# Moving a GpSimd queue's scattered row sends to just behind the numbering they need

## The chip, the cores and the metric

The program runs on one core of one Trainium2 chip. The metric is the time of one execution on the device in microseconds (us), the median of the runs shown; lower is better.

## The reference, cut to what is computed

x has 16 batches of 256 rows of 512 numbers; ctx has the same shape. Four residual layers follow each other, the first three inside a batch, the fourth across all batches:

```python
x = x + xattn_ref(layernorm(x), ctx, ...)        # latent attention: 4 x 128 latent rows, softmax, a norm over all, relu, out_w
x = x + ffn_lora(layernorm(x), ...)              # base_w and the two best of 8 low-rank experts
x = x + multi_head(layernorm(x), ctx, ctx)       # 8 heads over 512 columns, 32 rows each
x = x + moe(layernorm(x), router, gate, up, down)

def moe(xf):                                     # all 16 * 256 = 4096 rows
    E, TOPK, CAP = 64, 8, 256 per expert (what is beyond it is dropped)
    topw, topi = top_k(softmax(xf @ router), 8); topw /= sum(topw)
    xe[e, pos] = xf[tok]                         # rows of expert e, numbered in order of tokens
    y = (silu(xe @ gate) * (xe @ up)) @ down     # 64 experts, 512 -> 192 -> 512
    out[tok] += y[e, pos] * topw
```

## The kernel before, in words

The first three layers run as one software pipeline over the 16 batches. Its clock is the *key chunk*: a batch has 8 heads with 4 chunks of 128 keys, so 32 chunks, and chunk n of all 512 stands at order n. `schedule()` (L87 to L117) makes a list of events with an order number for each engine and sorts it; each engine's program then goes through its own list. At order n stand, on TensorE, the scores of key chunk n (L686), on ScalarE its exponentials `p_t` (L956), and around them, at offsets from a batch's start that the tables L47 to L84 give, everything else:

- `TENSOR`, `SCALAR`, `VECTOR`, `GPSIMD`, `SYNC` (L47 to L61) place the *preparation* of a batch (layers one and two, and the stacks of keys and queries of layer three), begun 64 orders before its own chunks.
- `TENSOR_OUT`, `SCALAR_OUT`, `VECTOR_OUT`, `GPSIMD_OUT`, `SYNC_OUT` (L63 to L69) place the *dispatch* of a batch, counted from the end of its chunks: the norm of its rows, the router's product (`route`, L739), the softmax and the eight best (`peak`, `top0` to `top2`), the numbering of the slots (`place0` to `place2`, with L750 to L753 on TensorE, the last step being `slot_i`, L1290), and the writing of the normed rows with their number and weights into `rows` (`rows0`, `rows1`, L1231).

GpSimd has little arithmetic in the pipeline. In each batch it raises several variances to the power -1/2 (`norm_rstd`, L1371 and L1373; `lat_rstd`, L1414 and L1416, for the latent layer), adds the two layers' results to x (L1409), and in two groups of four it adds the weights of two chunks (`add_weights`, L1435 to L1443: `p_sum`, orders 5 to 8 and 21 to 24 of a batch) so that TensorE has fewer sums to make (L713).

Beside that it *sends*: 16 indirect DMAs a batch (2 halves of 128 rows x 8 chosen experts, L1454), each of which writes 128 rows of 577 numbers from `rows` in SBUF to the slots in DRAM that `slot_i` names:

```python
    elif what == "send":
        k, n = divmod(place, TOPK)
        w.wait_ge(slots_ok, b + 1)
        w.wait_ge(slots_filled, 16 * (NEXP + 1))
        e.indirect_dma_start(out=slots_dram, in_=rows[b % 2][:, k, :], ...).then_inc(sent[b % 2], 16)
```

`slots_ok` is raised by L1290 on VectorE. The slots were filled with a default before (L484, on SyncE, `slots_filled`). `rows` has two buffers: VectorE's L1231 of batch b waits until the sends of batch b-2 have landed (`sent`). After the pipeline comes the last dispatch, and then the expert stage: 64 experts, each beginning with a load of its slots (`x_slots`), which waits for all sends of all batches; TensorE's first product there is L784.

Of the kernel before, what the change touches and what calls it, by code (L numbers as in the profile page):

```python
# [32 lines left out]
class Count:  # L33
# [5 lines left out]
    def up(self, by=1):  # L39
# [25 lines left out]
SCALAR_OUT = {"x0": 38.25, "x1": 40.25, "exp": 42.5}  # L65
VECTOR_OUT = {"stats0": 10.25, "stats1": 12.75, "rows0": 16.5, "rows1": 17.75, "peak": 42.25, "top0": 43.75,
              "top1": 43.75, "top2": 43.75, "place0": 44.5, "place1": 44.5, "place2": 46.5}
GPSIMD_OUT = {"rstd": 14.25, "send": 63}
SYNC_OUT = {"out": 10}  # L69

TENSOR_TAIL = {"sums0": -4, "sums2": -3.5, "sums1": 0.25}
# [15 lines left out]
def schedule(dims, prepare, tail, maxima, dispatch, core):  # L87

    B, HALF, NHEAD, C = dims["B"], dims["HALF"], dims["NHEAD"], dims["T"] // P
    H4 = NHEAD // HALF
    QUAD, SLOTS = C * H4, NHEAD * C
    AHEAD = LEAD * H4
    out = []
    if "fill" in core:
        late = dims["NEXP"] - FIRST_FILLS
        out += [(prepare["k0"] - PREPARE, 0, ("fill", n)) for n in range(FIRST_FILLS)]
        out += [(FILL_FROM + n * FILL_SLOTS / late - PREPARE, 0, ("fill", FIRST_FILLS + n)) for n in range(late)]
    for n in range(B * SLOTS):  # L100
        if "key" in core:
            out.append((n, 0, ("key", n)))
        if "score" in core:
            out.append((n - AHEAD, 1, ("score", n)))
        if "add" in core and n // H4 % C == 1:
            out.append((n + 1, 2, ("add", n)))
        if "weighted" in core and n % H4 == 0:
            out.append((n + WEIGHTED, 2, ("pv", n // H4)))
    for quad in range(B * HALF):
        out += [(QUAD * (quad + 1) - AHEAD - 1 + o, 3, ("tail", quad, what)) for what, o in maxima.items()]  # L110
        out += [(QUAD * (quad + 1) + o, 3, ("tail", quad, what)) for what, o in tail.items()]
    for b in range(B):
        out += [(SLOTS * b - PREPARE + o, 4, ("prep", b, what)) for what, o in prepare.items()]
        for what, o in dispatch.items():
            for n in range(HALF * dims["TOPK"] if what == "send" else 1):
                out.append((SLOTS * (b + 1) + o + n, 5, ("disp", b, what, n)))
    return [(at, ev) for at, _, ev in sorted(out, key=lambda x: x[:2])]  # L117


# [20 lines left out]
def build(nc, a, out, slots_dram, dims):  # L140
# [21 lines left out]
    BC = NHEAD * C  # L162

    tensor_order = schedule(dims, TENSOR, TENSOR_TAIL, TENSOR_MAX, TENSOR_OUT, ("key", "score", "weighted"))
    scalar_order = schedule(dims, SCALAR, SCALAR_TAIL, SCALAR_MAX, SCALAR_OUT, ("key",))
    vector_order = schedule(dims, VECTOR, VECTOR_TAIL, VECTOR_MAX, VECTOR_OUT, ("score",))
    gpsimd_order = schedule(dims, GPSIMD, {}, {}, GPSIMD_OUT, ("add",))
    sync_order = schedule(dims, SYNC, {}, SYNC_MAX, SYNC_OUT, ("fill",))
# [1386 lines left out]
```

## Time and profile before

| | |
|---|---|
| median of 3 runs | 1741.16 us (1738.98 to 1742.28) |
| span of the profiled execution, first to last instruction | 1799.6 us |
| own time of the profiled execution | not among the times given; the span is the lower bound |
| TensorE busy | 1593.1 us, 89% of the span |
| VectorE, ScalarE, GpSimd busy | 66%, 54%, 53% |
| mean granted clock of TensorE | 0.945 |

The stages in the profiled execution: up to about 90 us the loads fill the pipeline; from there to 1131 us the batches run; up to 1200 us the last dispatch runs with TensorE nearly idle; then the experts run to the end. "PE" is TensorE, "DVE" VectorE, "ACT" ScalarE, "POOL" GpSimd, "SP" SyncE. A row of the trace gives the start in us, the busy time in us, the engine, the line and the tiles, and in brackets the idle time before it with what ended it.

### The profile page before, as it was taken

Reading aid. Unit: us, or ns where it says so; the run is one execution under the profiler, and the core shown is the slowest. Engines: PE = TensorE matmul, PEld = TensorE weight load, DVE = VectorE, ACT = ScalarE, POOL = GpSimd, SP = SyncE. Lnnn points to the kernel's source line nnn. Section 1 sums busy time; section 2 is a strip of 40 time slices with the busy share of each in tenths; the row PEclk is TensorE's granted clock in tenths of the full one; section 3 lists DMA queues with packets and bytes.
Section 4 is the critical chain, followed back from the end, with each engine's and each line's share of the span. In section 5 each row is a group of like instructions: output and inputs, shape, how many; then the busy total and the mean of one; then the engine's idle time right before and its main releaser. Section 6 shows DMA issues by size and latency. Waiting matters only on the chain.

```text
span 1799.6 us, 25136 instructions
## 1 busy us (share of the span) xinstructions
PE 1593.1 (89%) x8144; PEld 1022.0 (57%) x8144; DVE 1191.2 (66%) x2674; ACT 971.3 (54%) x1938; POOL 953.5 (53%) x889
## 2 busy tenths in 40 slices
PE   5799999989999999999999988329998999999995
PEld 2444454444454454444444443229987888888884
DVE  2477778767767877877877865217765767666652
ACT  3345665655655665665665635115554555555552
POOL 4122326455464455455455446556666666666665
PEclk8889999999999999999999989659999999999997
DMA  9957654363363363352342230059999999999995
GB/s 330 303 150 254 229 144 129 121 187 112 124 210 110 116 193 103 101 168 84 89 136 65 58 99 23 21 182 245 253 255 245 254 258 247 255 250 268 245 237 82
DMA packets 148337, 311.91 MB, mean 173 GB/s; under 512 B 27674, under 2 KB 37786, under 8 KB 148208
## 3 DMA queue, kind: packets, MB, share of 16 engines
q1 hardware_dynamic: 109296, 238.89, 42.8%
q0 software_dynamic: 38912, 71.43, 18.1%
q8 instruction: 65, 1.06, 0.2%
q14 instruction: 64, 0.52, 0.1%
HBM read 141.25 MB, written 155.91 MB: 165 GB/s over the span
## 4 chain that ended last, share of the span: by engine, by line
PE 46%; DMA 20%; issue 12%; DVE 10%; another core or an unknown queue 3%; SPq 3%; ACT 3%; POOL 2%; DVEq 1%; POOLq 0%; ACTq 0%
DMA out_rows<-y_slots,row_ids 18%; PE bank L686 7%; PE bank L698 6%; PE bank L677 5%; PE bank L655 3%; PE bank L720 3%; PE bank L600 2%; DVE max_col L1192 2%; SPq L484 2%; PE bank L613 2%; PE bank L606 2%; PE bank L628 2%; POOL out_rows L1501 2%; PE bank L739 1%
## 5 line engine op out<-in xcount | busy, mean ns | idle before, releaser
L1192 DVE TENSOR_REDUCE max_col<-bank 128x1 f32<-128x512 f32 x512 | 340.2, 682 | 148.8 <-PE bank L677 142.0
L956 ACT ACTIVATE p_t<-bank 128x512 f32<-128x512 f32 x512 | 294.3, 596 | 206.7 <-PE bank L686 183.3
L1501 POOL DMA_INDIRECT out_rows<-y_slots,row_ids x128 | 222.6, 1739 | 203.3 <-DMA out_rows<-y_slots,row_ids 160.9
L1454 POOL DMA_INDIRECT slot_rows<-row,slot_i x256 | 255.0, 996 | 77.6 <-issue 76.9
L686 PE MATMUL bank<-q_stack,k_stack 98*128 98x512 f32 x512 | 277.1, 544 | 4.9 <-ACT p_t L956 4.1
L1442 POOL TENSOR_TENSOR p_sum<-p_t 128x512 f32<-128x512 f32 x128 | 168.3, 1320 | 195.9 <-ACT p_t L956 194.0
L677 PE MATMUL bank<-k_stack,q_stack 96*128 96x512 f32 x512 | 212.9, 417 | 4.6 <-DVE max_col L1192 4.3
L686 PEld LDWEIGHTS bank<-q_stack,k_stack 98*128 98x128 f32 x512 | 97.6, 192 | 191.4 <-issue 163.3
L1491 POOL TENSOR_TENSOR down_lo<-down,down_hi 96x1024 fp32r<-96x1024 f32 x64 | 188.4, 2944 | 15.3 <-DVE down_hi L1350 15.3
L1319 DVE TENSOR_TENSOR x_slots_t_lo<-bank,x_slots_t_hi 128x512 fp32r<-128x512 f32 x128 | 88.3, 690 | 160.6 <-ACT x_slots_t_hi L1008 160.6
L795 PE MATMUL bank<-gate_up_hi,x_slots_t_hi 128*128 128x384 f32 x512 | 186.1, 364 | 0.6 <-DVE x_slots_t_lo L1319 0.5
L796 PE MATMUL bank<-gate_up_lo,x_slots_t_hi 128*128 128x384 f32 x512 | 174.6, 341 | 0.0
L797 PE MATMUL bank<-gate_up_hi,x_slots_t_lo 128*128 128x384 f32 x512 | 174.5, 341 | 0.0
L1028 ACT ACTIVATE y_slots<-bank,x_slots 128x512 f32<-128x512 f32 x128 | 88.1, 688 | 128.3 <-PE bank L819 125.3
L1340 DVE TENSOR_TENSOR gate_up_lo<-gate_up,gate_up_hi 128x768 fp32r<-128x768 f32 x128 | 142.7, 1116 | 7.2 <-issue 7.2
L698 PE MATMUL bank<-p_t,v_t 128*32 128x512 f32 x1024 | 140.7, 622 | 0.2 <-DVE head_sb L1208 0.2
L784 PE MATMUL bank<-ident,x_slots 128*128 128x128 f32 x512 | 80.7, 281 | 66.1 <-DMA x_slots<-slot_rows 65.8
L655 PE MATMUL bank<-base_w,x_t 128*128 128x512 f32 x256 | 129.8, 620 | 0.0
L677 PEld LDWEIGHTS bank<-k_stack,q_stack 96*128 96x128 f32 x512 | 99.0, 194 | 53.0 <-issue 29.3
L1371 POOL TENSOR_SCALAR row_rstd<-row_mv 128x2 f32<-128x2 f32 x48 | 10.9, 228 | 199.3 <-DVE row_mv L1078 199.3
L784 PEld LDWEIGHTS bank<-ident,x_slots 128*128 128x128 f32 x512 | 62.9, 143 | 91.1 <-DMA x_slots<-slot_rows 40.0
L1038 ACT CAST gate_up_hi<-gate_up 128x768 fp32r<-128x768 f32 x128 | 105.4, 824 | 13.4 <-DMA down<-in_down 13.4
(178 smaller groups left out, 3246.5 us busy)
## 6 DMA issues: line engine op xcount, KB each, us to landing
gate_up<-in_gate_up SPq DMA_DIRECT2D x64, 768.0 KB
slot_rows<-row SPq DMA_DIRECT2D x64, 577.0 KB, 8.0
x_slots<-slot_rows SPq DMA_DIRECT2D x64, 577.0 KB
k_stack<-prob SPq DMA_DIRECT2D x192, 128.0 KB, 3.8
down<-in_down SPq DMA_DIRECT2D x64, 384.0 KB
q_stack<-x_t SPq DMA_DIRECT2D x128, 128.0 KB
x<-in_x SPq DMA_DIRECT2D x16, 512.0 KB, 3.6
ctx<-in_ctx SPq DMA_DIRECT2D x16, 512.0 KB, 4.5
```

The costliest lines, as they stand in the source:

```text
L655: e.matmul(bank[:, :], x_t[:, k, c, :], base_w[:, c, :], start=c == 0, stop=False)
L677: e.matmul(psum[2 + n % 2][:, :], q_st[b % 2][0:SK, head, c * P:(c + 1) * P], k_st[b % 2][0:SK, head, :], start=True, stop=True).then_inc( ...
L686: e.matmul(psum[n % 2][:, :], k_st[b % 2][0:SKM, head, j * P:(j + 1) * P], q_st[b % 2][0:SKM, head, :], start=True, stop=True).then_inc(fu ...
L698: m = e.matmul(psum[4][h * DQ:(h + 1) * DQ, :], v_t[b % 2][:, j, head + h, :], p_t[step % 2][:, h, :], start=j == 0, stop=j == C - 1)
L795: e.matmul(bk[:, 0:2 * INNER], xt_hi[u % 3][:, c, :], gu_hi[nw][:, c, :], start=c == 0, stop=False)
L796: e.matmul(bk[:, 0:2 * INNER], xt_hi[u % 3][:, c, :], gu_lo[nw][:, c, :], start=False, stop=False)
L797: m = e.matmul(bk[:, 0:2 * INNER], xt_lo[u % 3][:, c, :], gu_hi[nw][:, c, :], start=False, stop=c == C - 1)
L956: e.activation(p_t[step % 2][:, h, :], psum[n % 2][:, :], ACT.Exp, scale=SCALE).then_inc(free[n % 2], 1)
L1192: e.tensor_reduce(max_col[quad % 2][:, h, c:c + 1], psum[2 + n % 2][:, :], X, ALU.max, negate=True).then_inc(free[2 + n % 2], 1)
L1454: e.indirect_dma_start(out=slots_dram, in_=rows[b % 2][:, k, :], in_offset=None, out_offset=bass.IndirectOffsetOnAxis(ap=slot_i[b % 2][:, ...
L1491: e.tensor_tensor(dn_lo[nw][:, :, :], dn[i][:, :, :], dn_hi[nw][:, :, :].bitcast(F32), ALU.subtract).then_inc(dn_lo_ok, 1)
L1501: e.indirect_dma_start(out=out, out_offset=bass.IndirectOffsetOnAxis(ap=row_ids[e_ % NI][:, q, :].bitcast(U32), axis=0), in_=ye[e_ % NY][: ...
```

## The change

It moves the 16 sends of every batch in GpSimd's order and touches nothing else.

```diff
-GPSIMD_OUT = {"rstd": 14.25, "send": 63}
+GPSIMD_OUT = {"rstd": 14.25, "send": 47}
+SENDS = (1, 1.6, 2.2, 2.8, 3.4, 4, 4.6, 5.2, 10.1, 10.7, 11.3, 11.9, 12.5, 13.1, 14.1, 14.7)
...
         for what, o in dispatch.items():
-            for n in range(HALF * dims["TOPK"] if what == "send" else 1):
-                out.append((SLOTS * (b + 1) + o + n, 5, ("disp", b, what, n)))
+            for n, later in enumerate(SENDS if what == "send" else (0,)):
+                out.append((SLOTS * (b + 1) + o + later, 5, ("disp", b, what, n)))
```

Counted in a batch's orders 0 to 31, the sends of the batch two starts earlier stood at 31 and 0 to 14, one for each order. They stand now at 16 to 20.2 (eight), at 25.1 to 28.1 (six), and at 29.1 and 29.7 (two). VectorE's numbering (`place2`) stands at 14.5. The orders of TensorE, VectorE, ScalarE and SyncE are the same as before. Line numbers of the changed kernel are one higher from L69 on.

GpSimd before, one batch of the pipeline (`p_sum` the sums of weights, `lat_all` the latent norm, `row_rstd` and `x_rstd` the other norms, `DMA slot_rows` a send):

```order
L1442 TENSOR_TENSOR p_sum<-p_t 128x512 x4
L1414 TENSOR_SCALAR lat_all<-lat_all 128x1
L1416 TENSOR_TENSOR lat_all<-lat_all,neg_half 128x1
L1371 TENSOR_SCALAR row_rstd<-row_mv 128x2
L1373 TENSOR_TENSOR row_rstd<-row_rstd,neg_half 128x2
L1377 TENSOR_TENSOR row_off<-row_mv,row_rstd 128x2
L1379 TENSOR_SCALAR row_off<-row_off 128x2
L1454 DMA slot_rows<-row,slot_i 16384x577 x6
L1442 TENSOR_TENSOR p_sum<-p_t 128x512
L1454 DMA slot_rows<-row,slot_i 16384x577
L1371 TENSOR_SCALAR x_rstd<-x_mv 128x2
```

The same place after the change:

```order
L1374 TENSOR_TENSOR row_rstd<-row_rstd,neg_half 128x2
L1455 DMA slot_rows<-row,slot_i 16384x577 x8
L1443 TENSOR_TENSOR p_sum<-p_t 128x512 x4
L1415 TENSOR_SCALAR lat_all<-lat_all 128x1
L1417 TENSOR_TENSOR lat_all<-lat_all,neg_half 128x1
L1455 DMA slot_rows<-row,slot_i 16384x577 x6
L1372 TENSOR_SCALAR row_rstd<-row_mv 128x2
L1374 TENSOR_TENSOR row_rstd<-row_rstd,neg_half 128x2
L1378 TENSOR_TENSOR row_off<-row_mv,row_rstd 128x2
L1380 TENSOR_SCALAR row_off<-row_off 128x2
L1455 DMA slot_rows<-row,slot_i 16384x577 x2
L1443 TENSOR_TENSOR p_sum<-p_t 128x512
```

Eight sends now stand ahead of the second group of additions and `lat_all`, six between that and the second norm, and two behind it; none is left in the first half of the batch.

GpSimd before, the end of the pipeline (`down_lo` is the first work of the expert stage):

```order
L1454 DMA slot_rows<-row,slot_i 16384x577 x7
L1371 TENSOR_SCALAR row_rstd<-row_mv 128x2
L1373 TENSOR_TENSOR row_rstd<-row_rstd,neg_half 128x2
L1442 TENSOR_TENSOR p_sum<-p_t 128x512 x4
L1454 DMA slot_rows<-row,slot_i 16384x577 x16
L1371 TENSOR_SCALAR row_rstd<-row_mv 128x2
L1373 TENSOR_TENSOR row_rstd<-row_rstd,neg_half 128x2
L1454 DMA slot_rows<-row,slot_i 16384x577 x32
```

and after the change:

```order
L1455 DMA slot_rows<-row,slot_i 16384x577 x8
L1443 TENSOR_TENSOR p_sum<-p_t 128x512 x4
L1455 DMA slot_rows<-row,slot_i 16384x577 x8
L1372 TENSOR_SCALAR row_rstd<-row_mv 128x2
L1374 TENSOR_TENSOR row_rstd<-row_rstd,neg_half 128x2
L1455 DMA slot_rows<-row,slot_i 16384x577 x32
```

Eight of the sixteen sends of batch 13 now stand ahead of the last additions; the 32 sends of batches 14 and 15 stay where they were.

## Rows read from the trace of the kernel before

**Rows 1.** Busy time by window; columns PE, PEld, DVE, ACT, POOL, clock, DMA share, GB/s

```profile
213.20:275.70 62.50, 62.16 (x319) 31.79 (x317) 50.30 (x129) 40.51 (x82) 19.11 (x26) 1.00 0.48 143
275.70:343.40 67.70, 64.06 (x319) 32.28 (x317) 51.97 (x129) 40.42 (x82) 35.56 (x42) 0.97 0.47 149
551.70:616.70 65.00, 62.72 (x318) 31.75 (x317) 50.83 (x128) 40.35 (x82) 34.98 (x42) 1.00 0.48 146
275.70:1017.10 741.40, 700.78 (x3488) 355.35 (x3487) 560.33 (x1398) 444.04 (x892) 386.34 (x462) 0.98 0.42 127
```

**Rows 2.** Timeline of PE around two waits of one batch

```profile
864.09 1.17 PE L606 MATMUL bank<-ident,prob 128*128 128x128 f32 x8 [1.30 <-ACT prob L890]
...
906.04 0.56 PE L649 MATMUL bank<-ident,gated 128*128 128x128 f32 x2 [2.36 <-DVE gated L1170]
```

**Rows 3.** Timeline of PE at a small product, and of ACT, which waits for it

```profile
860.70 0.28 PE L709 MATMUL bank<-ident,max_col 128*16 128x128 f32 x1
```

```profile
862.54 0.26 ACT L963 CAST max_hi<-bank 16x128 fp32r<-16x128 f32 x1 [1.90 <-remote]
```

**Rows 4.** Waits of ACT, 300 to 1100 us: total, times, longest

```profile
ACT xn L853 <- POOL x_off L1379: 26.1, 11, 2.4
ACT max_hi L963 <- remote: 20.8, 7, 3.5
```

**Rows 5.** Costliest groups of POOL over the whole execution

```profile
L1454 POOL DMA_INDIRECT slot_rows<-row,slot_i x256 | 255.0, 996 | 77.6 <-issue 76.9
L1442 POOL TENSOR_TENSOR p_sum<-p_t 128x512 f32<-128x512 f32 x128 | 168.3, 1320 | 195.9 <-ACT p_t L956 194.0
```

**Rows 6.** Timeline of DVE, the numbering and the rows behind it

```profile
262.11 0.17 DVE L1290 TENSOR_SCALAR slot_i<-slot 128x16 int32<-128x16 f32 x1
...
264.95 0.54 DVE L1231 TENSOR_SCALAR row<-x,row_mv,row_rstd 128x512 f32<-128x512 f32 x1
...
277.17 0.74 DVE L1109 SCALAR_TENSOR_TENSOR theta<-theta,lat_all,ln_gamma 128x512 f32<-128x512 f32 x1
```

**Rows 7.** Timeline of POOL in the same batch

```profile
269.97 2.62 POOL L1442 TENSOR_TENSOR p_sum<-p_t 128x512 f32<-128x512 f32 x2 [9.37 <-ACT p_t L956]
272.91 2.60 POOL L1442 TENSOR_TENSOR p_sum<-p_t 128x512 f32<-128x512 f32 x2 [0.32 <-ACT p_t L956]
276.14 0.19 POOL L1414 TENSOR_SCALAR lat_all<-lat_all 128x1 f32<-128x1 f32 x1 [0.63 <-DVE lat_all L1104]
...
284.09 0.22 POOL L1371 TENSOR_SCALAR row_rstd<-row_mv 128x2 f32<-128x2 f32 x1 [7.11 <-DVE row_mv L1078]
```

**Rows 8.** Timeline of ACT and of PE behind that latent norm

```profile
278.73 0.63 ACT L900 ACTIVATE theta<-theta 128x512 f32<-128x512 f32 x1
```

```profile
279.57 1.98 PE L628 MATMUL bank<-theta,out_w 128*128 128x512 f32 x4
```

**Rows 9.** Timeline of POOL in the last dispatch

```profile
1120.27 5.23 POOL L1442 TENSOR_TENSOR p_sum<-p_t 128x512 f32<-128x512 f32 x4 [5.57 <-ACT p_t L956]
...
1144.93 0.97 POOL L1454 DMA_INDIRECT slot_rows<-row,slot_i  x1 [0.30 <-issue]
1153.93 0.22 POOL L1371 TENSOR_SCALAR row_rstd<-row_mv 128x2 f32<-128x2 f32 x1 [8.03 <-DVE row_mv L1078]
...
1155.73 1.28 POOL L1454 DMA_INDIRECT slot_rows<-row,slot_i  x1 [0.76 <-DVE slot_i L1290]
1158.97 0.97 POOL L1454 DMA_INDIRECT slot_rows<-row,slot_i  x1 [1.95 <-issue]
...
1197.81 0.97 POOL L1454 DMA_INDIRECT slot_rows<-row,slot_i  x1 [0.30 <-issue]
```

**Rows 10.** Timeline of PE and of DVE in the last dispatch

```profile
1139.14 3.65 PE L739 MATMUL bank<-route_w,x_t 128*128 128x64 f32 x16 [5.76 <-issue]
...
1204.18 1.94 PE L784 MATMUL bank<-ident,x_slots 128*128 128x128 f32 x8 [38.50 <-DMA x_slots<-slot_rows]
```

```profile
1148.34 0.29 DVE L1238 TENSOR_REDUCE r_max<-bank 128x2 f32<-128x128 f32 x1 [12.66 <-remote]
```

## The prediction

> **What bounds the kernel now.** I read the busy times by window first, one window for each batch. The one batch that runs in full without sends takes 62.50 us and TensorE is busy for 62.16 of them: the pipeline is bound by TensorE with nothing to spare. The next batch is the first with sends among its orders; it takes 67.70 us with the same 319 matmuls, of which 1.9 us are longer matmuls at a mean clock of 0.97 and 3.3 us are idle. The best batch with sends takes 65.00 us, and eleven together 741.40 us, 67.4 each [rows 1]. So in the profiled execution a batch with sends costs 4.9 us more than the one without, and everything turns on what that is.
>
> The timeline of TensorE shows where it idles there: 1.30 us for the softmax's result and 2.36 us for the gates [rows 2], both short chains between TensorE, VectorE and ScalarE, with GpSimd in neither. Both lie inside the stretch of the batch where the sends stand. One step deeper: a small product of TensorE starts at 860.70, takes 0.28 us and ends at 860.98, but ScalarE, idle, takes it up only at 862.54 [rows 3]. The 1.6 us between are nobody's work. The waits of ScalarE list this kind as "remote", 20.8 us in 7 cases [rows 4], that is, the profile shows no semaphore event that ended them. So in the recorded execution, messages from TensorE come late while sends run back to back.
>
> Is that so without a recorder? The span is 1799.6 us, the median of the runs 1741.16: 58.4 us between them. The excess of the eleven batches is 741.40 - 11 x 62.50 = 53.9 us. If every batch took 62.5 us in the runs that are timed, that alone would give 92% of the gap. **My main reading: the lateness is the recorder's**, as the missing events suggest, and the timed runs have none to give back. A rule of the Trainium skill speaks against this (page "Runtime: NRT & Kernel Launch", section "The ~15µs preamble/postamble breakdown"): a profile's total is above the reported time by some 6 us whatever the kernel. By it the other 52 us would be no recorder's cost. Here the measured gap (58.4 us, span against median) is nearly ten times that, and the measurement decides, though it doesn't say which instructions pay for it.
>
> **What the change moves.** The work is the same: 256 sends of 996 ns, with 76.9 us of idle issue, 0.30 each [rows 5], a pace of 1.28 us (0.97 + 0.30 [rows 9]). GpSimd is busy for 19.1 of 62.5 us in the batch without sends, so for the amount there is room; the question is the place. Nobody waits much for GpSimd before: the one wait on it that ScalarE's list shows, 26.1 us in 11 times [rows 4], is of a norm's own chain, and stays.
>
> *The first group, eight sends ahead of the additions.* The numbering ends at 262.11 + 0.17 = 262.28 [rows 6]. The first send of a group that waited starts 0.76 us later [rows 9], at 263.04. Eight at 1.28 us end the group at 273.28, less the last gap of 0.30: the additions can start at about 273.0. Before, they started at 269.97, when the weights came, and ended at 275.51, with `lat_all` at 276.14 [rows 7]. Now four of them take 5.2 us in a row [rows 9] and end at 278.2; `lat_all` starts at about 278.3, 2.2 us late. The cover was 269.97 - 263.04 = 6.9 us, and with the 0.63 us ahead of `lat_all` and the 0.32 us within the additions 7.9 us; it would hold eight sends at 1.0 us, not at 1.28.
>
> *Who pays.* Behind `lat_all` stand, each with little between them, VectorE's scaling at 277.17 [rows 6], ScalarE's relu at 278.73, ending at 279.36, and TensorE's product with out_w at 279.57, 0.2 us later [rows 8]. The 2.2 us reach TensorE less that 0.2: 2.0, and I take 2.1 since VectorE has column maxima queued behind the scaling, which TensorE's next transposes want. Its order is fixed and its queue full [rows 1], so an idle stretch isn't made up.
>
> *The second group, six sends between `lat_all` and the second norm.* They run from about 279.3 to 287.3 (first one 0.3 longer). The norm started at 284.09 when its moments came [rows 7]; these come 2.1 us later now, at 286.2. So it is late by a further 1.1 us. The chain to TensorE has other matmuls of the scores beside it; between nothing and 1.1 us reach it, and I take 0.3, nearer to nothing, since ScalarE's rows wait there by less than that. The two sends of the third group stand ahead of one addition that comes a batch's start later and are covered.
>
> *What is freed.* The sends leave orders 31 to 14. There they are beside the softmax and the gate chains; in my main reading that is worth nothing, between 0 and 4.9 us of [rows 1].
>
> *Sum for the batches.* 2.1 + 0.3 = 2.4 us, in 13 batches: 31 us. Bounds: nothing (pace 1.0) and, with half as much again for the second group, 3.2 x 13 = 42.
>
> *The tail.* Before, sixteen sends ran from the last additions to 1145.9, and then the last norm waited for its moments until 1153.93 [rows 9], behind the router's softmax, which started at 1148.34 though its product ended at 1142.79 [rows 10]. Then 32 sends ran to 1198.8, and TensorE waited 38.5 us for the first expert's rows [rows 10]. Half of the sixteen now go ahead of the additions, and GpSimd is free 8 x 1.28 = 10.2 us sooner. Without the late messages the norm would be wanted at about 1142 by my count, 3.9 us ahead of 1145.9: this is gained, 4 us. Bounds: nothing, if the moments don't come sooner, and 10. The 32 sends of 41 us stay.
>
> **Sum.** Median 1741.2 + 31 - 4 = 1768, and with a little of the lateness granted as real, 1766 us. In the profiled execution's terms the same is its 1799.6 with +27, and less what lateness the new place of the sends takes away there.
>
> **Rivals.** (A) *The lateness is real.* Then each timed batch gives back 4.9 us, less about 1 us that stays with the new places; with the 2.4 us paid that is 1.5 us won, 13 x 1.5 = 20, and 6 us in the tail: 1741 - 26 = 1715 us. For: rows 2 and 3 are measurements; this is the other side of my forecast. It wins from the point where more than 2.4 us a batch of the 4.9 are real. Against: 54 of the 58 us by which the profiled execution is longer are just this excess. (B) *The pace is the recorder's too.* The 0.30 us between sends is idle that no work explains. Without it eight sends take 7.8 us and fit the cover of 7.9: batches at nothing, the tail 0 to -4: 1737 to 1741, about no change. Against: nothing in a trace can show it. (C) *VectorE holds GpSimd up.* After the wait, the second send of the last dispatch came 1.95 us late, not 0.30 [rows 9]. In the first group VectorE writes the 2 x 512 numbers of `rows` at 264.95 [rows 6] and 1.7 us later, and if each costs 1.65 us in the place of 0.30 once or twice, the lateness is 3.9 to 5.5 us: +4.1 x 13 = 53, 1790 us. The Trainium skill has this as a rule (page "SBUF — State Buffer", the box on the "DVE blocks DMA" trap): while VectorE runs certain SBUF-to-SBUF operations, GpSimd can't write the descriptors of its DMAs. Before, sends ran beside many operations of VectorE with a mean of 996 ns, so it isn't general. (D) *The order stands but the waits decide*: no, the sends are tied to GpSimd's order, and eight of them need 10 us wherever they stand.
>
> **Chances.** Main 0.38, C 0.08, A 0.36, B 0.18. A measurement of this kernel can tell about 0.2%, 3.5 us, from no change. B is split between same and faster, so: faster 0.38, same 0.15, slower 0.47. The range goes down to 1712, which takes in most of A (1700 to 1725), and up to 1785 for the main case with its upper bound. The slower cases alone would have 1750 to 1790.
>
> **What the changed profile would show.** In a middle batch: the second additions start behind the eighth send, 10 to 11 us behind `slot_i`, without a wait for `p_t` before them, and TensorE has an idle stretch of about 2 us ahead of L628's or L709's product, that isn't there before. The waits of 1.3 and 2.4 us ahead of L606 and L649 are gone, in each theory; new "remote" waits may stand between orders 16 and 30. If the second additions still start on `p_t`, the pace is less than I took and (B) holds. If the time falls by more than 10 us, the lateness was real. If sends in the first group show idle over 1 us beside L1231, (C). The forecast is wrong if the lateness isn't the recorder's, or if GpSimd's delay doesn't reach TensorE.

## The result and the profile after

The changed kernel takes 1771.79 us, median of 4 runs (1770.47 to 1777.06), against 1740.46 for the kernel before in 4 runs of the same comparison: a ratio of 1.0198, 95% interval 1.0172 to 1.0223. It is slower by 31 us. The forecast was 1766 us.

| | before, first profile | before, second profile | after |
|---|---|---|---|
| span, us | 1799.6 | 1733.3 | 1770.7 |
| own time of that execution | not given | 1735.03 | 1772.49 |
| 12 batches, from the first slots' numbers to the thirteenth's | 809.7 | 756.1 | 782.8 |
| from there to the last slots' numbers | 95.9 | 83.1 | 93.0 |
| from there to the end | 631.9 | 633.9 | 634.9 |

The second profile of the kernel before is of the first experiment below; it is the one to compare with, since its own time is one that the kernel before has in timed runs. Against it the change loses 26.7 us in twelve batches (2.2 each), 9.8 in the last dispatches and 1.0 after. That is 37 us between these two executions, and 31 between the medians; the 6 us of difference are within the spread of single executions.

The 2.2 us of a batch are of two kinds. Busy time of the twelve batches together, before (second profile) and after; the columns are length, then PE, PEld, DVE, ACT, POOL, clock, DMA share, GB/s:

```profile
260.21:1016.29 756.08, 742.55 (x3768) 378.65 (x3770) 613.68 (x1513) 478.05 (x954) 416.80 (x498) 0.99 0.44 132
```

```profile
260.02:1042.84 782.82, 755.46 (x3768) 381.00 (x3770) 626.48 (x1513) 482.30 (x954) 416.48 (x498) 0.98 0.43 127
```

Per batch, TensorE is idle for 1.1 us before and 2.3 after, and its same 3768 matmuls take 1.1 us more at a lower mean granted clock. In the last dispatches it is alike: of the 9.8 us, 4.1 are idle and 5.8 are longer matmuls, at a mean clock of 0.79 in the place of 0.87.

Single batches, in the same columns: two of the changed kernel and one of the kernel before in its second profile.

```profile
520.57:585.30 64.73, 62.60 (x318) 31.70 (x317) 52.30 (x128) 40.95 (x81) 35.25 (x42) 1.00 0.49 148
325.58:390.68 65.10, 63.63 (x318) 32.11 (x317) 52.30 (x128) 40.93 (x81) 34.97 (x42) 0.97 0.50 150
```

```profile
828.21:890.61 62.40, 62.06 (x318) 31.78 (x317) 51.22 (x127) 40.51 (x81) 34.99 (x42) 1.00 0.38 106
```

This batch of the kernel before is 62.40 us, with all its sends, the length that its first profile showed for the batch without any [rows 1]; the twelve take from 62.4 to 63.9. TensorE is idle for 0.3 us in it. A batch of the changed kernel has 2.1 us of idle TensorE at a clock of 1.00 (first row, four batches are like it), or 1.5 us of idle and matmuls that take 1 us more (second row, five batches). In these the granted clock is at the lower of its two levels, 1.2 GHz, for 3.4 us behind a stop of 1.44 us:

```profile
342.27 0.51 PE L678 MATMUL bank<-k_stack,q_stack 96*128 96x512 f32 x1 [1.44 <-DVE max_col L1193]
```

```profile
342.60:346.00 3.40, 3.40 (x13) 1.01 (x12) 2.82 (x5) 1.35 (x3) 2.65 (x3) 0.50 0.33 129
```

The same stop of 1.44 us stands in the batches whose clock stays at 1.00. What decides between them isn't shown.

The timeline of GpSimd in the changed kernel, from the first group of sends on, answers to [rows 7]:

```profile
521.53 1.08 POOL L1455 DMA_INDIRECT slot_rows<-row,slot_i  x1 [2.43 <-DVE slot_i L1291]
...
530.61 0.97 POOL L1455 DMA_INDIRECT slot_rows<-row,slot_i  x1 [0.30 <-issue]
531.60 4.98 POOL L1443 TENSOR_TENSOR p_sum<-p_t 128x512 f32<-128x512 f32 x4
536.69 0.19 POOL L1415 TENSOR_SCALAR lat_all<-lat_all 128x1 f32<-128x1 f32 x1
```

Eight sends, 1.28 us apart, fill 521.53 to 531.60; the additions start with no wait for their weights and run back to back. VectorE meanwhile, of the same batch:

```profile
529.87 0.68 DVE L1215 TENSOR_TENSOR x<-x,head_sb 128x512 f32<-128x512 f32 x1
...
533.65 2.96 DVE L1105 SCALAR_TENSOR_TENSOR lat_all<-lat_all 128x1 f32<-128x1 f32 x1
536.53 1.27 DVE L1193 TENSOR_REDUCE max_col<-bank 128x1 f32<-128x512 f32 x2
537.73 0.73 DVE L1110 SCALAR_TENSOR_TENSOR theta<-theta,lat_all,ln_gamma 128x512 f32<-128x512 f32 x1
```

L1105 works on one number for each of 128 rows. It takes 2.96 us here, until the last addition ends. Two column maxima stand behind it, and TensorE waits for one of them, then again at the end of the quad:

```profile
537.26 0.50 PE L678 MATMUL bank<-k_stack,q_stack 96*128 96x512 f32 x1 [1.44 <-DVE max_col L1193]
...
540.00 0.27 PE L710 MATMUL bank<-ident,max_col 128*16 128x128 f32 x1 [0.64 <-DVE max_col L1193]
```

1.44 + 0.64 = 2.1 us is all the idle of TensorE in this batch. The groups of VectorE from 270 to 1010 us, of the changed kernel and of the kernel before (second profile), show that L1105 is held in each batch:

```profile
L1105 DVE SCALAR_TENSOR_TENSOR lat_all<-lat_all 128x1 f32<-128x1 f32 x12 | 37.6, 3130 | 0.4
L1215 DVE TENSOR_TENSOR x<-x,head_sb 128x512 f32<-128x512 f32 x22 | 14.8, 673 | 0.0
```

```profile
L1104 DVE SCALAR_TENSOR_TENSOR lat_all<-lat_all 128x1 f32<-128x1 f32 x12 | 2.6, 219 | 0.4
L1214 DVE TENSOR_TENSOR x<-x,head_sb 128x512 f32<-128x512 f32 x24 | 28.8, 1198 | 0.0
```

Before, L1104 took 219 ns; after, the same operation takes 3130. It reads two operands in SBUF, as each of GpSimd's additions does. The Trainium skill has the rule (page "SBUF — State Buffer", section "SBUF: two separate sides"): the port pair that VectorE and GpSimd share is an exclusive lock, taken for a whole instruction, also by a VectorE operation with two SBUF inputs against a GpSimd one that reads SBUF. The trace agrees with the lock: the column maxima, which read PSUM and stand beside the same additions, take 683 ns in this window, against 682 before. It shows one thing more: VectorE can miss its turn between additions that stand ready one behind the other (L1105 starts within the second one and is held through the third and the fourth, 1.25 us each). It doesn't always miss it, as the run with six ahead shows.

One batch of the twelve is longer than the others, the eighth with 67.63 us. There GpSimd pauses before the second send, and the additions start 1.9 us later:

```profile
719.34 0.98 POOL L1455 DMA_INDIRECT slot_rows<-row,slot_i  x1 [2.17 <-issue]
```

The pause stands ahead of the 114th send of the program. Every trace with 256 sends, of both kernels and of all the runs below, has a pause of 2.1 to 2.2 us ahead of the 114th send, wherever in a batch it stands (from 4 to 28 us behind the slots' numbers), and one of 1.95 to 2.1 us ahead of the 226th, 112 sends later; the run with 32 sends has none. What GpSimd does there isn't shown.

The last batches, in the changed kernel's timeline of TensorE, and GpSimd beside the second of these waits:

```profile
1056.32 0.80 PE L687 MATMUL bank<-q_stack,k_stack 98*128 98x512 f32 x1 [4.85 <-ACT p_t L957]
...
1100.96 0.80 PE L687 MATMUL bank<-q_stack,k_stack 98*128 98x512 f32 x1 [5.40 <-ACT p_t L957]
```

```profile
1088.21 1.29 POOL L1455 DMA_INDIRECT slot_rows<-row,slot_i  x1 [0.75 <-DVE slot_i L1291]
...
1098.90 4.95 POOL L1443 TENSOR_TENSOR p_sum<-p_t 128x512 f32<-128x512 f32 x4
...
1122.04 0.22 POOL L1372 TENSOR_SCALAR row_rstd<-row_mv 128x2 f32<-128x2 f32 x1 [8.08 <-DVE row_mv L1079]
```

Here eight sends stand ahead of the additions, which start 11.4 and 11.7 us behind the slots' numbers; in the kernel before they start 4.6 and 5.2 us behind them, since these batches have no preparation beside them and their chunks come faster. ScalarE's `p_t` buffers wait for the additions, and TensorE for ScalarE.

### The profile page after: what moved, and what is told of

The parts are those of the page before. It is cut to its first block and busy times, and to the rows that moved or that the text cites. A ratio compares the mean times of both kernels' runs of the same rounds, so it can differ in the third digit from the quotient of the medians.

```text
span 1770.7 us, 25136 instructions
## 1 busy us (share of the span) xinstructions
PE 1591.2 (90%) x8144; PEld 1018.7 (58%) x8144; DVE 1216.0 (69%) x2674; ACT 978.3 (55%) x1938; POOL 958.2 (54%) x889
## 5 line engine op out<-in xcount | busy, mean ns | idle before, releaser
L957 ACT ACTIVATE p_t<-bank 128x512 f32<-128x512 f32 x512 | 298.5, 597 | 242.5 <-PE bank L687 199.1
L1502 POOL DMA_INDIRECT out_rows<-y_slots,row_ids x128 | 226.8, 1772 | 201.2 <-DMA out_rows<-y_slots,row_ids 147.9
L687 PE MATMUL bank<-q_stack,k_stack 98*128 98x512 f32 x512 | 279.3, 548 | 18.7 <-ACT p_t L957 16.6
L678 PE MATMUL bank<-k_stack,q_stack 96*128 96x512 f32 x512 | 215.2, 422 | 20.8 <-DVE max_col L1193 20.5
L687 PEld LDWEIGHTS bank<-q_stack,k_stack 98*128 98x128 f32 x512 | 97.5, 192 | 210.2 <-issue 151.1
L678 PEld LDWEIGHTS bank<-k_stack,q_stack 96*128 96x128 f32 x512 | 99.7, 195 | 69.4 <-DVE max_col L1193 34.5
L656 PE MATMUL bank<-base_w,x_t 128*128 128x512 f32 x256 | 125.8, 604 | 0.0
L1372 POOL TENSOR_SCALAR row_rstd<-row_mv 128x2 f32<-128x2 f32 x48 | 10.9, 228 | 196.7 <-DVE row_mv L1079 196.1
```

Source lines behind the costliest of these rows:

```text
L678: e.matmul(psum[2 + n % 2][:, :], q_st[b % 2][0:SK, head, c * P:(c + 1) * P], k_st[b % 2][0:SK, head, :], start=True, stop=True).then_inc( ...
L687: e.matmul(psum[n % 2][:, :], k_st[b % 2][0:SKM, head, j * P:(j + 1) * P], q_st[b % 2][0:SKM, head, :], start=True, stop=True).then_inc(fu ...
L957: e.activation(p_t[step % 2][:, h, :], psum[n % 2][:, :], ACT.Exp, scale=SCALE).then_inc(free[n % 2], 1)
L1502: e.indirect_dma_start(out=out, out_offset=bass.IndirectOffsetOnAxis(ap=row_ids[e_ % NI][:, q, :].bitcast(U32), axis=0), in_=ye[e_ % NY][: ...
```

## The experiments

All times are medians; "before" is the kernel before in runs of the same comparison, 1736.9 to 1737.2 us. A ratio is that of the comparison, with its 95% interval; with few runs it can differ by some tenths of a per cent from the ratio of the two medians. Places are relative to order 47, as in the change's `SENDS`.

What TensorE does in a batch, the mean of the twelve in the profiled execution of each, in us:

| kernel | length | idle | busy | mean granted clock |
|---|---|---|---|---|
| before, second profile | 63.0 | 1.1 | 61.9 | 0.99 |
| the change | 65.2 | 2.3 | 63.0 | 0.98 |
| six ahead | 66.3 | 2.3 | 64.0 | 0.96 |
| six ahead and one between | 63.9 | 1.8 | 62.2 | 0.99 |
| seven ahead and one between | 66.4 | 2.3 | 64.1 | 0.96 |
| the latent norm between | 65.9 | 2.8 | 63.1 | 0.98 |
| three ahead | 62.4 | 0.8 | 61.7 | 1.00 |

So much of what the runs lose and win is not idle time but longer matmuls, where the granted clock is lower.

**The kernel before, profiled again.** No edit.

> The kernel before, unchanged, profiled once more, since its profiled execution was 58 us longer than its timed runs. If that lateness belongs to the recording as such, the span is again near 1800 us and a batch with sends takes 67 us against 62.5 without. If it belonged to that one execution, the span is near 1739 us and a batch with sends takes about 62.5 us like the one without.

One execution, own time 1735.03 us, span 1733.3. The twelve batches take 62.4 to 63.9 us, 63.0 on average. So the lateness of rows 2 and 3 belonged to that one execution: profiling as such doesn't bring it, and no timed run is as long as that one.

**No sends in the batches.** The kernel before with batches 0 to 13 not sent at all. Their rows never reach the experts, so the result is not the program's; the experts' work keeps its size:

```diff
         for what, o in dispatch.items():
+            if what == "send" and b < B - 2:
+                continue
...
-            return 16 * HALF * TOPK * (b // 2)
+            return 16 * HALF * TOPK * (1 if b == B else 0)
```

> The kernel before without the 224 sends of batches 0 to 13 (those rows never reach the slots; the experts' work keeps its size). Theory P (place): before, the sends in the timed runs cost nothing in the batches, so only the tail gives something, 0 to 6 us: 1735 to 1741. Rival L (the sends are late-makers for everybody, in the timed runs too): 4.9 us in 11 to 13 batches come back, 1741 - 54 to 64 = 1677 to 1687.

1716.46 us against 1736.91, ratio 0.9889 (0.9849 to 0.9930). That is between the two theories and in the range of neither: 19 us under P's, 29 over L's. In the trace the twelve batches take 748.8 us, 62.4 each, so the sends of the kernel before cost 0.6 us a batch (7 us) and not 4.9, and L falls; the last dispatches give 5.3 us by the traces and the experts 4.3, together more than the 6 that P allowed.

**Six ahead.**

```diff
-SENDS = (1, 1.6, 2.2, 2.8, 3.4, 4, 4.6, 5.2, 10.1, ..., 13.1, 14.1, 14.7)
+SENDS = (1, 1.6, 2.2, 2.8, 3.4, 4, 10.1, ..., 13.1, 14.1, 14.7, 15.3, 15.9)
```

> The change with 6, 6 and 4 sends in its groups in the place of 8, 6 and 2. Theory P: the first group ends 2 x 1.28 = 2.6 us sooner, that is within its cover but for about 0.4 us, so the 2.1 us a batch are back: 1772 - 27 = 1745, between 1737 and 1749. Rival N (neighbours: sends in the second half of a batch cost by what runs beside them there, wherever they stand in GpSimd's order): nothing or two eighths of the loss comes back, 1764 to 1772.

1779.98 us (1.0254, 1.0222 to 1.0286): slower than the change. Both theories fell. The timelines of VectorE, GpSimd and TensorE in a batch of it show why:

```profile
864.09 3.48 DVE L1215 TENSOR_TENSOR x<-x,head_sb 128x512 f32<-128x512 f32 x1
```

```profile
863.26 5.44 POOL L1443 TENSOR_TENSOR p_sum<-p_t 128x512 f32<-128x512 f32 x4
870.57 0.19 POOL L1415 TENSOR_SCALAR lat_all<-lat_all 128x1 f32<-128x1 f32 x1 [1.87 <-DVE lat_all L1105]
```

```profile
868.23 0.50 PE L678 MATMUL bank<-k_stack,q_stack 96*128 96x512 f32 x1 [1.54 <-DVE max_col L1193]
```

Now the additions end only about half a microsecond late (13.9 us behind the slots' numbers against 13.4 before). But the first of them no longer waits for weights, and so the short wait in the middle of the four, 0.32 us in [rows 7], is gone. In the kernel before, VectorE's L1214 got in there and took 1.74 us; here it takes 3.48. The column maxima behind it are late, the latent moments too, and now GpSimd waits for VectorE. L1215 ends at 867.57, while GpSimd's additions, with no wait between them, run to 868.70 and take 5.44 us in the place of 4.95: here VectorE did get its turn, between the third addition and the fourth, which took 1.76 us in the place of 1.25. This gave the new theory, Q: what decides is whether the additions leave a gap where VectorE has an operation with two inputs in SBUF. By this run a gap isn't the only way in.

**The first group alone.** The eight of groups two and three at the places of the kernel before's last eight:

```diff
-... 10.1, 10.7, 11.3, 11.9, 12.5, 13.1, 14.1, 14.7)
+... 24, 25, 26, 27, 28, 29, 30, 31)
```

> The change with the first group of eight where it puts it, and the other eight at the orders where the kernel before has its last eight. Theory P: all of the first group's delay, 2.1 us in 13 batches, 27 us, and nothing of the second's 0.3: 1741 + 27 = 1768, from 1764 to 1772. Rival N: the loss is shared by number of sends, half of it: 1756.

1784.01 us, but from 1770.91 to 1797.38 (1.0241, 1.0187 to 1.0296). So the whole loss is there without the later groups, as P had it, and more. The profiled execution is the slowest of the four. It has batches of 64.5 us and three of 70.2 to 71.3; in one of those L1215 took 5.99 us, TensorE idle for 4.05. In these three TensorE had waited 1.0 to 1.15 us earlier, at L687 for the DMA of `q_stack`, and L1215 starts 10.5 us or more behind the slots' numbers in the place of 9.3, just ahead of the additions. The same operations at the same places cost 2 or 8 to 9 us a batch, by which of VectorE's operations the additions catch. No forecast by sums of lateness has that.

**The later groups alone.**

```diff
-SENDS = (1, 1.6, 2.2, 2.8, 3.4, 4, 4.6, 5.2, 10.1, ...)
+SENDS = (10.1, 10.7, 11.3, 11.9, 12.5, 13.1, 14.1, 14.7, 24, 25, 26, 27, 28, 29, 30, 31)
```

> Eight sends in the change's second and third group's places (six between the latent norm and the second norm, two behind), none ahead of the additions; the other eight at the orders of the kernel before's last eight. My prediction gave the second group 0.3 us a batch: 13 x 0.3 = 4, 1741. If it costs nothing (the trace after shows no idle of TensorE that belongs to it): 1733 to 1739. Rival N (sends in the second half of a batch cost wherever they stand): half of the change's loss, 1754.

1741.24 us in 10 runs, ratio 1.0018 (0.9993 to 1.0043): not to be told from before, and on my 1741. Its steady batches take 62.66 us, 0.26 over the 62.40.

**Five ahead.**

```diff
+SENDS = (1, 1.6, 2.2, 2.8, 3.4, 10.1, 10.7, 11.3, 11.9, 12.5, 14.1, 14.7, 15.3, 15.9, 16.5, 22.2)
```

> Five sends ahead of the additions, then 5, 5 and 1. New theory Q (port): what costs is that additions, once late, run back to back and leave VectorE's operation with two inputs in SBUF no gap; the loss comes as soon as the first addition doesn't wait for its weights. Five sends end 7.2 us behind the slots' numbers, the weights come at 7.7: VectorE's operations are as short as in the kernel before, batches at 62.4 to 63.0 us, and the last two batches, where chunks come faster, lose 2 to 4 us: 1735 to 1745. Rival D (each send ahead costs its share): 5/8 of 33, 1757.

1735.42 us in 10 runs (0.9987, 0.9963 to 1.0012). One send fewer ahead, moved with another to the end of the list, and the loss is gone: from six ahead to five it is 45 us. (The two profiled executions are 50 us apart; 40 of these are in the twelve batches and 13 in the last dispatches, and in the rest five ahead is 3 us longer.) That is a step, as theory Q has it, not a share for each send. Ten of its twelve batches take 62.40 to 62.42 us, one 62.72. The eighth is the best evidence of all, in the same program; GpSimd's timeline and VectorE's:

```profile
697.50 1.08 POOL L1455 DMA_INDIRECT slot_rows<-row,slot_i  x1 [2.47 <-DVE slot_i L1291]
700.75 0.98 POOL L1455 DMA_INDIRECT slot_rows<-row,slot_i  x1 [2.16 <-issue]
...
705.56 4.96 POOL L1443 TENSOR_TENSOR p_sum<-p_t 128x512 f32<-128x512 f32 x4
```

```profile
705.84 5.25 DVE L1215 TENSOR_TENSOR x<-x,head_sb 128x512 f32<-128x512 f32 x1
```

GpSimd pauses for 2.16 us in the place of 0.30 ahead of the 114th send. The additions come late, run in one piece, hold L1215 for 5.25 us, and this batch takes 68.28 us. A pause longer by 1.9 us cost 5.9.

**Six ahead and one between the first two additions.**

```diff
+SENDS = (1, 1.6, 2.2, 2.8, 3.4, 4, 6.5, 10.1, 10.7, 11.3, 11.9, 12.5, 13.1, 14.1, 14.7, 15.3)
```

> As the run with six ahead (1780), but a seventh send stands between the first and the second addition, so that the additions end 1.2 us later. Theory Q: the send is a gap in which VectorE's L1215 gets in; it takes about 1.2 us in the place of 3.5, TensorE's idle 1.5 us ahead of L678 goes; lateness of the latent norm about 1.2 us stays as a cost: 1741 + 13 x 1.2 = 1757, from 1747 to 1765. Rival D (only the delay of the additions counts): 1.2 us a batch more than six ahead, 1795.

1757.36 us (1.0121, 1.0082 to 1.0161), 23 us less than six ahead, with more of GpSimd's work ahead of the last addition. As forecast:

```profile
523.64 1.01 DVE L1215 TENSOR_TENSOR x<-x,head_sb 128x512 f32<-128x512 f32 x1
...
527.42 1.93 DVE L1105 SCALAR_TENSOR_TENSOR lat_all<-lat_all 128x1 f32<-128x1 f32 x1
```

L1215 gets in beside the send; the three additions behind it hold L1105 for 1.93. The steady batch takes 63.7 us, 1.3 over the 62.4: the additions end 1.6 us late and the latent norm is 1.1 late. Against six ahead the additions end 1.1 us later, L1215 is held 2.5 us less, and the batch is shorter. So it isn't the lateness of the additions that cost most there.

**Seven ahead and one between the second and the third.**

```diff
+SENDS = (1, 1.6, 2.2, 2.8, 3.4, 4, 4.6, 7.5, 10.1, 10.7, 11.3, 11.9, 12.5, 13.1, 14.1, 14.7)
```

> The change with its eighth send moved between the second and the third addition: the additions end at the same time within 0.2 us, but VectorE's L1105 gets a gap and takes under 1 us in the place of 3.0. If the hold of VectorE alone costs: 1.4 us a batch less, 1753. If the delay of the latent norm alone is enough for the same idle time (my prediction's chain by lat_all, relu and L629): the idle moves from L678 to L710 or L629 and the time stays, 1768 to 1776.

1787.75 us (1.0289, 1.0249 to 1.0328): worse than both, and outside both of my alternatives. It didn't isolate what I meant it to. L1105 did get its gap (0.73 us), but the first additions start one send earlier than in the change and now meet L1215:

```profile
868.93 3.54 DVE L1215 TENSOR_TENSOR x<-x,head_sb 128x512 f32<-128x512 f32 x1
```

```profile
868.40 0.97 POOL L1455 DMA_INDIRECT slot_rows<-row,slot_i  x1 [0.31 <-issue]
869.38 2.53 POOL L1443 TENSOR_TENSOR p_sum<-p_t 128x512 f32<-128x512 f32 x2
```

With the latent norm as late as in the change (16.3 us behind the slots' numbers against 16.1), the batch takes 66.4 us on average, 1.2 more than the change's 65.2. So which operation is held matters beside the lateness. TensorE's idle is the same, 2.3 us; the 1.2 us are longer matmuls, at a mean clock of 0.96 against 0.98. Since one hold went and another came, this run doesn't say what the hold costs by itself.

**The latent norm between the additions.** The change with another place for `lat_rstd`:

```diff
-GPSIMD = {..., "lat_rstd": 25, ...}
+GPSIMD = {..., "lat_rstd": 22.5, ...}
```

> The change, eight sends ahead, but the latent norm stands between the second and the third addition. By the trace after, VectorE could have the moments 0.2 us before the second addition ends, and L1105 gets its gap there; the norm then starts 13.6 us behind the slots' numbers, as in the kernel before, though the additions still end 2.2 us late and later by 0.8. If the latent norm's lateness and VectorE's hold are what costs: 2 us in 12 batches come back, less 0.4 us a batch for ScalarE's waits on the additions, 1750 (1742 to 1756). If TensorE pays for the late additions themselves (ScalarE waits for them 27 us in all): 1772 or more.

1782.14 us (1.0246, 1.0210 to 1.0282). The second alternative held, for a reason that the timelines of ScalarE and TensorE show:

```profile
874.25 0.60 ACT L957 ACTIVATE p_t<-bank 128x512 f32<-128x512 f32 x1 [1.62 <-POOL p_sum L1443]
```

```profile
874.90 0.50 PE L687 MATMUL bank<-q_stack,k_stack 98*128 98x512 f32 x1 [1.02 <-ACT p_t L957]
```

The norm was on time (13.7 us behind the slots' numbers), L1105 took 0.50 us, and TensorE's waits at L678 and L710 went. In their place came 1.02 us for `p_t`, 0.35 for `p_sum`, and, in eight of the batches, 1.01 at L635 for the second norm's rows, since the sends that stand ahead of that norm now end later. The additions ended 1.5 us later than in the change, and VectorE's scalings, now beside them, took 1.6 us each in the place of 0.74. Late additions have more than one way to TensorE.

**The last two as before.** The change, but batches 12 and 13 sent where the kernel before sends them:

```diff
-            for n, later in enumerate(SENDS if what == "send" else (0,)):
+            places = SENDS if b < B - 4 else tuple(range(16, 32))
+            for n, later in enumerate(places if what == "send" else (0,)):
```

> The change for batches 0 to 11, with the sends of batches 12 and 13 at the kernel before's orders. If the change loses 10 us in the last two batches (4.9 and 5.4 us of TensorE's idle ahead of its score products, where I had forecast 4 us gained), this is 1772 - 10 = 1762, from 1758 to 1766. If those waits only take the place of others: 1770 to 1774.

1765.42 us (1756.05 to 1767.50; 1.0147, 1.0107 to 1.0186). The last dispatches take 83.2 us in its trace, as in the kernel before. The median is within what I expected. It differs from the change's by 6 us, not 10, with a range of 11 us in four runs; the traces say 10.

**Three ahead.** What the others point to: a first group that a pause can't make late, and the last two batches apart.

```diff
+SENDS = (1, 1.6, 2.2, 10.1, 10.7, 11.3, 11.9, 12.5, 14.1, 14.7, 15.3, 15.9, 16.5, 22.2, 22.3, 22.4)
+SENDS12 = (1, 1.6, 2.2, 10.1, ..., 13.1, 14.1, 14.7, 15.3, 22.2, 22.3, 22.4, 22.5)
+SENDS13 = (1, 1.6, 2.2, 10.1, ..., 13.1, 14.1, 14.7, 15.3, 15.4, 15.5, 15.6, 15.7)
...
+            places = {B - 4: SENDS12, B - 3: SENDS13}.get(b, SENDS)
```

> Three sends ahead of the additions, then 5, 5 and 3; batch 12 with 3, 9 and 4, batch 13 with 3 and 13, since the last two batches' chunks come faster. Five ahead had one batch of 68 us, where a pause of 2.2 us on GpSimd made the first addition late; three leave 3.2 us of cover, so all batches take 62.4 us: 6 us less than five ahead's 1735. GpSimd's last 48 sends start with three of them ahead of the last additions, 3.8 us less. Together 1727, from 1721 to 1733. If the tail isn't bound by GpSimd, 1729 to 1733; if the five-ahead's batches gained nothing against the kernel before, 1737.

1728.08 us in 9 runs (1721.27 to 1730.77), ratio to before 0.9939 (0.9917 to 0.9960): faster than both kernels, by 9 and by 44 us. All twelve batches take 62.41 to 62.48 us. Its last dispatches gain nothing: the first expert's product starts 118.5 us behind the thirteenth slots' numbers, before 118.2. There GpSimd, free sooner, waits for the numbers of the batch before the last (0.75 us ahead of its last 32 sends); the 3.8 us that I counted were not GpSimd's to give.

## Why the prediction was right, and where not

**The sign and the size were right, and the size in part by luck: the chain behind the latent norm was another, the tail had the wrong sign, and lower clock, which the sum has no term for, is about half of what was lost.**

- *"The lateness is the recorder's", worth nothing in the timed runs.* The consequence held: the batches of the kernel before take 63.0 us in its second profile, so there were 0.6 us to give back, not 4.9, and rival A fell with that. The cause as I named it did not hold: a second profile doesn't have the lateness. It was that one execution's, and what made it late is open. The Trainium skill's figure of 6 us between a profile's total and the reported time (page "Runtime: NRT & Kernel Launch", section "The ~15µs preamble/postamble breakdown") is of another pair of numbers than these; in the two executions with both numbers the span is 1.7 and 1.8 us under the execution's own time.
- *The first group, 2.1 us a batch.* In a batch at full clock TensorE's new stops are 2.1 us. On average over the twelve its idle time grew by 1.1 us and its matmuls by 1.1, and the sum has only the first kind. Each link as far as `lat_all` stood: pace 1.28, additions without a wait, the latent norm at 16.1 us behind the slots' numbers against 14.0, 2.1 late (I had 2.2). The link behind it was another than I wrote. TensorE's larger wait is for a column maximum queued behind the held L1105, before the norm is even done; I had put it behind the norm and the relu. I had counted GpSimd's lateness and not what its unbroken additions do to VectorE. In the change both end together, so the sum came out; in the runs with six and with seven ahead it would not have. That is luck.
- *The second group, 0.3 us a batch.* In the change TensorE has no wait for what hangs on that norm, so it costs nothing. Where the first group is away it is 0.26 us a batch.
- *Batches: 31 us in 13.* Measured 26.7 in 12 by the traces, 2.2 each against 2.4.
- *The tail, 4 us gained.* This term failed: 9.8 us were lost. I had let half of the sixteen go ahead of the last additions at no price, and had said nothing of batch 14. The row to weigh was the additions' own wait in the last batch, 5.57 us [rows 9], with 10.9 us of sends to go ahead of them; in the second profile they start 5.2 us behind the slots' numbers. The gain that I forecast is there (the last slots' numbers come 12.9 us behind the ones before, not 17.5), and the two stops of 4.85 and 5.40 us eat it twice over; the matmuls of this stretch take 5.8 us more besides.
- *The whole.* The forecast had 27 us in the terms of the profiled execution. The traces have 37: 14 more in the tail and 4 less in the batches. The medians, 31 us apart, are nearer to it than the traces are.
- *Rival B, the pace without the recorder*: no. Were it 1.0 us, eight ahead would have cost nothing.
- *Rival C, VectorE stops the descriptors*: no. In the group ahead of the additions the gaps are 0.30 us beside L1232. The 1.95 us that the prediction read as VectorE's doing [rows 9] stand ahead of the 226th send, where every trace with 256 sends has them. What waits here is VectorE, and, where VectorE does get in, GpSimd's arithmetic (the fourth addition of six ahead, 1.76 us).

## What to carry to other kernels

Operations on GpSimd that read SBUF cost VectorE more in a row than with gaps between them. Work put ahead of such a row removes the waits that were the gaps, so the price isn't the lateness and comes in a step (five sends ahead nothing, six 43 us against the kernel before, some 11 of them in the last dispatches). Where TensorE is the bottleneck, a stop can cost more than its own length: behind one of 1.44 us the matmuls took another 1 us at the lower clock in five batches of twelve. Where a queue's idle time is to be filled, leave the size of its largest pause free, here 2 us, and count the room again in the batches at the end, whose pace is another. And take the profile's own time before arguing from its waits: an execution 58 us over the timed runs is worth a second one.

## What the runs showed of the hardware that was not expected

VectorE's operation with two SBUF inputs was held through up to four of GpSimd's operations standing ready, up to 5.99 us, though each is 1.25 us. In the runs with six ahead and with the latent norm between, it got its turn between the third and the fourth of them; what decides isn't shown. In two runs it was shown as started about 0.45 us ahead of the first addition and was held all the same (868.93 against 869.38 above). GpSimd's sends don't hold it: L1215 beside sends took 0.68 us. GpSimd's own pause of some 2 us stands ahead of its 114th and 226th send in every trace that has them. And one program's timed runs went from 1771 to 1797 us. In the slowest of them, the one profiled, batches of 64.5 and of 71 us differ by whether L1215 is done before the additions start; whether that is what tells the timed runs apart isn't shown.
